# A perceiver layer on one core: in the feed-forward stage, the high part of a weight block against both halves of the tokens in one product of 512 columns

### What is the reference?

```python
def _silu_and_mul(gate_up):
    d = gate_up.shape[-1] // 2
    g, u = (gate_up[..., :d], gate_up[..., d:])
    return jax.nn.silu(g) * u
shared_out = _silu_and_mul(xf @ shared_w1.T) @ shared_w2.T
...
gate_up = jnp.einsum('th,eoh->teo', xf, w1)
act = _silu_and_mul(gate_up)
moe_out = jnp.einsum('te,tei,ehi->th', combine, act, w2)
return (moe_out + shared_out).reshape(B, S, Hd)
```

### What was edited?

The high and the low part of the tokens become the two halves of one tile, xn_both, side by side for each block of 128 features. The first projections run through project_wide: the high part of a weight block is multiplied with all 512 columns of both halves in one matmul, which fills a whole PSUM bank, and the low part with the 256 columns of the high half, added to the bank's first half. The vector engine then adds the bank's two halves (add_halves), for the gate into a tile of SBUF that the silu reads, for the up projection into the first half of the gate's bank. The order of the vector engine's work in a step changes accordingly.

```diff
--- before.py
+++ after.py
@@ -893,6 +893,15 @@
                              (t.xn_hi[:, k, :], t.xn_lo[:, k, :])) for k in range(KD)], True, True)
 
 
+def project_wide(pe, t, f, bank, w, s):
+
+    for k in range(KD):
+        at = slice(k * P, (k + 1) * P)
+        pe.matmul(bank[:, :], f.w_hi[:, s, w, at], t.xn_both[:, k, :, :].rearrange("p v s -> p (v s)"), start=k == 0, stop=False)
+        mm = pe.matmul(bank[:, 0:TOK], f.w_lo[:, s, w, at], t.xn_hi[:, k, :], start=False, stop=k == KD - 1)
+    return mm
+
+
 def accumulate(pe, t, f, hi, lo, s, last):
 
     for b in range(BATCH):
@@ -1654,6 +1663,7 @@
     gate_hi, up_hi, cols_hi = sem("ffn_gate_hi"), sem("ffn_up_hi"), sem("ffn_cols_hi")
     gate_lo, up_lo, cols_lo = sem("ffn_gate_lo"), sem("ffn_up_lo"), sem("ffn_cols_lo")
     gate_filled, silu_done, weighted, up_filled = (sem("ffn_" + x) for x in ("gate", "silu", "weighted", "up"))
+    gate_added, up_added = sem("ffn_gate_added"), sem("ffn_up_added")
     act_ready, act_hi, act_lo, summed, y_ready, stored = (
         sem("ffn_" + x) for x in ("act", "acthi", "actlo", "summed", "y", "stored"))
     GBK, UBK = (t.bank[4], t.bank[5]), (t.bank[6], t.bank[7])
@@ -1716,10 +1726,8 @@
                                ACT.Copy).then_inc(hi_done, 1)
 
             def silu(at):
-                act.wait_ge(gate_filled, at.times(1, 1))
-                if has(at, -2):
-                    act.wait_ge(weighted, at.times(1, -1))
-                act.activation(silu_of(at), GBK[at.par][:, 0:TOK], ACT.Silu).then_inc(silu_done, 1)
+                act.wait_ge(gate_added, at.times(1, 1))
+                act.activation(silu_of(at), f.gate[:, at.par, :], ACT.Silu).then_inc(silu_done, 1)
 
             def act_high(at):
                 act.wait_ge(act_ready, at.times(1, 1))
@@ -1767,15 +1775,19 @@
                 dve.tensor_tensor(f.w_lo[:, at.par, 0, :], f.wt[:, at.par, 0, :],
                                   f.w_hi[:, at.par, 0, :].bitcast(F32), ALU.subtract).then_inc(gate_lo, 1)
 
+            def add_halves(at, to, bank, filled, added):
+                dve.wait_ge(filled, at.times(1, 1))
+                dve.tensor_reduce(to, bank[:, :].rearrange("p (v s) -> p s v", v=2), AX.X, ALU.add).then_inc(added, 1)
+
             def weigh(at):
                 dve.wait_ge(silu_done, at.times(1, 1))
                 share = comb[:, bass.ds(at.pair(), 1), :].rearrange("p a s -> p (a s)")
                 dve.tensor_tensor(f.sgc[:, at.par, :], silu_of(at), share, ALU.mult).then_inc(weighted, 1)
 
             def activate(at):
-                dve.wait_ge(up_filled, at.times(1, 1))
+                dve.wait_ge(up_added, at.times(1, 1))
                 dve.wait_ge(weighted, at.times(1, 1))
-                dve.tensor_tensor(act_of(at), UBK[at.par][:, 0:TOK], f.sgc[:, at.par, :],
+                dve.tensor_tensor(act_of(at), GBK[at.par][:, 0:TOK], f.sgc[:, at.par, :],
                                   ALU.mult).then_inc(act_ready, 1)
 
             def act_low(at):
@@ -1785,11 +1797,15 @@
 
             def body(at):
                 if has(at, 0):
+                    add_halves(at, f.gate[:, at.par, :], GBK[at.par], gate_filled, gate_added)
+                if has(at, 2):
+                    turn_rows(at.after(2), 0, gate_lo, gate_turned)
+                if has(at, 0):
                     weigh(at)
                 if has(at, 2):
-                    turn_rows(at.after(2), 0, gate_lo, gate_turned)
                     turn_rows(at.after(2), 1, up_lo, up_turned)
                 if has(at, 0):
+                    add_halves(at, GBK[at.par][:, 0:TOK], UBK[at.par], up_filled, up_added)
                     activate(at)
                 if has(at, 1):
                     turn_cols(at.after(1))
@@ -1811,14 +1827,14 @@
             def gate(at):
                 pe.wait_ge(gate_lo, at.times(1, 1))
                 if has(at, -2):
-                    pe.wait_ge(silu_done, at.times(1, -1))
-                project(pe, t, f, GBK[at.par][:, 0:TOK], 0, at.par).then_inc(gate_filled, 1)
+                    pe.wait_ge(act_ready, at.times(1, -1))
+                project_wide(pe, t, f, GBK[at.par], 0, at.par).then_inc(gate_filled, 1)
 
             def up(at):
                 pe.wait_ge(up_lo, at.times(1, 1))
                 if has(at, -2):
                     pe.wait_ge(act_lo, at.times(1, -1))
-                project(pe, t, f, UBK[at.par][:, 0:TOK], 1, at.par).then_inc(up_filled, 1)
+                project_wide(pe, t, f, UBK[at.par], 1, at.par).then_inc(up_filled, 1)
 
             def add_up(at):
                 pe.wait_ge(cols_lo, at.times(1, 1))
@@ -1855,8 +1871,8 @@
         t = Tensors()
         sb = maker(whole, "t_")
         t.x_res = sb("x_res", [P, BATCH, DM])
-        t.xn_hi = sb("xn_hi", [P, KD, TOK], F32R)
-        t.xn_lo = sb("xn_lo", [P, KD, TOK], F32R)
+        t.xn_both = sb("xn_both", [P, KD, 2, TOK], F32R)
+        t.xn_hi, t.xn_lo = t.xn_both[:, :, 0, :], t.xn_both[:, :, 1, :]
         t.ident = sb("ident", [P, P])
         t.ones = sb("ones", [P, P])
         t.tri = sb("tri", [P, P])
@@ -2010,6 +2026,7 @@
             f.w_hi = sb("w_hi", [P, 2, 3, DM], F32R)
             f.w_lo = sb("w_lo", [P, 2, 3, DM], F32R)
             f.sgc = sb("sgc", [P, 2, TOK])
+            f.gate = sb("gate", [P, 2, TOK])
             f.a_hi = sb("a_hi", [P, 2, TOK], F32R)
             f.a_lo = sb("a_lo", [P, 2, TOK], F32R)
             f.wt = sb("wt", [P, 2, 3, DM])
```

### What did one profiled run look like?

The page is one execution under the profiler, slowest core; times in us unless marked ns, Lnnn a source line. Parts: engine busy times, 40 slices in busy tenths (PEclk is TensorE's granted clock), DMA queues, the critical chain, the costliest instruction groups (busy, mean ns, idle before and its releaser), DMA issues. The chain is left out here.

```text
span 2062.5 us, 35298 instructions
## 1 busy us (share of the span) xinstructions
PE 1957.8 (95%) x13432; PEld 1800.4 (87%) x13432; DVE 1243.6 (60%) x2235; ACT 902.7 (44%) x1367; POOL 870.8 (42%) x444
## 2 busy tenths in 40 slices
PE   7999999699999975999999969999999999999998
PEld 6989989588988964899999849999999999999998
DVE  5353443445344345777877656666666666666664
ACT  5343443334344343555555434444444444444442
POOL 0011111011112111555565426666666666666664
PEclk9999999899999996999999969999999999999999
DMA  7301111211111104454455189999999999999990
GB/s 219 98 31 41 37 46 42 80 54 31 42 36 37 42 21 115 130 146 142 144 143 140 56 149 211 224 187 189 188 198 182 188 188 191 189 197 187 186 188 21
DMA packets 335205, 254.56 MB, mean 123 GB/s; under 512 B 52244, under 2 KB 325718, under 8 KB 335032
## 3 DMA queue, kind: packets, MB, share of 16 engines
q1 hardware_dynamic: 335032, 252.25, 58.1%
HBM read 251.14 MB, written 1.05 MB: 122 GB/s over the span
## 5 line engine op out<-in xcount | busy, mean ns | idle before, releaser
L1698 POOL TENSOR_TENSOR f_w_lo<-f_wt,f_w_hi 128x1024 fp32r<-128x1024 f32 x198 | 539.7, 2726 | 309.9 <-ACT f_w_hi L1715 309.8
L70 PE MATMUL bank<-t_xn_hi,f_w_hi 128*128 128x256 f32 x1584 | 443.5, 280 | 2.2 <-DVE f_w_lo L1767 1.7
L72 PE MATMUL bank<-t_xn_hi,f_w_lo 128*128 128x256 f32 x1584 | 442.9, 280 | 0.0
L71 PE MATMUL bank<-t_xn_lo,f_w_hi 128*128 128x256 f32 x1584 | 442.9, 280 | 0.0
L1715 ACT ACTIVATE f_w_hi<-f_wt 128x1024 fp32r<-128x1024 f32 x297 | 314.1, 1058 | 78.1 <-DVE f_wt L1753 77.8
L70 PEld LDWEIGHTS bank<-t_xn_hi,f_w_hi 128*128 128x128 f32 x1584 | 299.0, 189 | 7.1 <-DVE f_w_lo L1767 2.4
L71 PEld LDWEIGHTS bank<-t_xn_lo,f_w_hi 128*128 128x128 f32 x1584 | 299.2, 189 | 3.7
L72 PEld LDWEIGHTS bank<-t_xn_hi,f_w_lo 128*128 128x128 f32 x1584 | 299.0, 189 | 0.0
L1753 DVE STREAM_TRANSPOSE f_wt<-f_nat 128x512 f32<-128x512 f32 x396 | 245.6, 678 | 9.0 <-PEq L1452 9.0
L1773 DVE TENSOR_TENSOR f_sgc<-bank,comb 128x256 f32<-128x256 f32 x99 | 42.0, 424 | 258.4 <-ACT bank L1722 253.7
L1722 ACT ACTIVATE bank<-bank 128x256 f32<-128x256 f32 x99 | 36.4, 368 | 333.0 <-PE bank L72 333.0
(11 more groups left out here) (290 smaller groups left out, 4722.3 us busy)
## 6 DMA issues: line engine op xcount, KB each, us to landing
f_nat<-in_L_ffn_w SPq DMA_DIRECT2D x352, 256.0 KB, 6.8
m_nat<-in_L_attn_in_proj_w SPq DMA_DIRECT2D x256, 128.0 KB, 2.9
f_nat_c<-in_L_ffn_w SPq DMA_DIRECT2D x64, 512.0 KB, 11.5
a_w_nat<-in_L_xattn_Wo SPq DMA_DIRECT2D x32, 512.0 KB, 3.7
m_nat_c<-in_L_attn_out_proj_w SPq DMA_DIRECT2D x32, 512.0 KB, 4.0
f_nat_c<-in_L_ffn_w SPq DMA_DIRECT2D x32, 384.0 KB, 8.3
f_nat<-in_L_ffn_shared_w SPq DMA_DIRECT2D x44, 256.0 KB, 10.2
a_p<-in_L_xattn_Wq SPq DMA_DIRECT2D x16, 512.0 KB, 5.6
```

Source lines behind the costliest of these rows:

```text
L70: pe.matmul(out, sh, mh, start=first and i == 0, stop=False)
L71: pe.matmul(out, sh, ml, start=False, stop=False)
L72: mm = pe.matmul(out, sl, mh, start=False, stop=last and i == n - 1)
L1698: pool.tensor_tensor(f.w_lo[:, at.par, w, :], f.wt[:, at.par, w, :], f.w_hi[:, at.par, w, :].bitcast(F32), ALU.subtract).then_inc(lo_done, 1)
```

### What were the times without the change?

| | before |
|---|---|
| median of three runs | 2067.05 us (2063.74 to 2067.7) |
| the profiled execution | 2064.28 us, span 2062.5 us |
| TensorE busy | 1957.8 us (95%) |
| vector engine busy | 1243.6 us (60%) |
| ScalarE busy | 902.7 us (44%) |
| GpSimd busy | 870.8 us (42%) |
| mean granted clock of TensorE | 0.977 |

### Did it help?

Change in run time: -0.23%.

The kernel after takes 2062.43 us in the median of 20 runs (2059.63 to 2067.32), the one before 2067.3 us in the median of the 20 runs beside them: ratio 0.9977, 95% interval 0.9971 to 0.9984, 4.9 us less. The forecast was 2057 us, 10 us less.

What follows compares the result with a forecast made beforehand. The prediction took TensorE to bound the feed-forward stage: 1584 blocks at 0.0065 us less give 10 us, the vector engine's added sums stay hidden, so 2067 - 10 = 2057 us, range 2048 to 2066.

Steps and rivals of the forecast that it cites:

- What bounds it: Feed-forward stage: TensorE sets the time, 721 matmuls filling 100.00 of 100 us, 8.32 us a step.
- The vector engine's sums: Two added sums per feed-forward step, 0.6 us each; vector engine at 6.9 of 8.3 us, so TensorE should not wait.
- the low part of the activations: act_low in each feed-forward step: would still end some 4 us before the second projection needs it.
- The way to slower: Sums reading PSUM pairs 256 elements apart take 1.6 us: step 8.9 us, total 2125 us; slower overall given 0.10.
- The saving per merged product: Gate and up projections: each block falls from 0.350 to 0.344 us, 0.0065 us less; 10 us over 1584 blocks.
- Its remark that the gain may shrink or double in the mixed order: First projections: the gain rests on a few ns per product and may shrink or double among mixed 512 and 256 columns.

Runs made afterwards that it cites:

- two wide, two narrow: The kernel after, with the projections' loop going over blocks in pairs, both 512-column products, then both 256-column ones: 2063.22 us, ratio 0.9979 to before.

### Why the forecast had the direction and the deciding engine right and the saving per product wrong

**What bounds it: right.** TensorE sets the time of the feed-forward stage. After the change it is busy for 100.00 of 100 us from 1500 to 1600 us at granted clock 1.00, and idle for 2.0 us in all ahead of the wide products.

**The vector engine's sums: right.** They were put at 0.6 us each and took 0.69 and 0.67; the engine's load was put at 6.9 us a step and is 84.75% of 8.307, 7.0 us; the low part of the activations was to be done some 4 us early and is done 3.8 us early. With the sums added to the old products the kernel took 2067.71 us, ratio 1.000 (0.9991 to 1.0009) to before, and its median step was the same 8347 ns. With the sums left out of the new one (and with them the product of high weights and low tokens) it took 2061.03 us, where the new one took 2062.43, and its median step was the same 8300 ns. The way to slower, a sum of 1.6 us because of its reads 256 elements apart, didn't come.

**The saving per merged product: the step that failed.** The forecast put a wide product at 0.227 us and a narrow one at 0.117, so 6.5 ns saved per block, 16 x 6.5 = 104 ns a step, 10 us. Measured: 50 ns a step, 4.9 us. The measured 2062.43 us lies in the stated range, 2048 to 2066, by the width of that range and not by a term of the sum. Where the rest went, from the starts in the two traces:

- Gate and up together fell from 5604 to 5567 ns, 37 instead of 104. In steady alternation a wide product takes 228.3 ns and a narrow one 118.3, together 346.7 (before: 350.2), not 343.7. That is 16 x 3 = 48 ns of the shortfall. The first three wide ones of each step take 237, 235 and 233 ns, another 20 ns.
- The second projection, which the diff doesn't touch, fell from 2753 to 2741 ns and gives 12 back. 37 + 12 = 49, the 50 but for rounding. But 2 to 3 of the 12 are not saved in every step: TensorE makes a single pause in this stretch, which is 0.2 us shorter in the kernel after and weighs on the mean. By the median step the saving is 47 ns, 4.7 us.

**The main cause of the measured outcome**: the gain is TensorE's alone, 3.5 ns per block once the alternation of a wide and a narrow product has settled, and no more, because a product of 512 columns has no price of its own that can be carried from one row to another. The runs show it. With all products at 512 columns, a row of 32 in the projections took 233.3 ns each on average, as much as two products of 256 (2 x 116.7), while the last five of the second projection in the same step took 226.7. With the eight wide products put first and the eight narrow ones behind, the wide ones took 234 ns, the second projection rose to 2787 ns, and the kernel took 2072.04 us, slower than before the change. With only the gate's projection wide, the projections gained 10 ns and the second projection lost 18 (24 by the medians), and the kernel took 2068.54 us, ratio 1.0007 (0.9996 to 1.0017). So in the all-wide row width gains nothing, and in the others the gain hangs on the order of wide and narrow. That the sequence sets the price is shown; why it does so isn't. In each run the step's length accounts for the time:

| what TensorE runs | gate + up, ns | second, ns | step, ns | median step, ns | 99 mean steps against before, us | median time against before in the same runs, us |
|---|---|---|---|---|---|---|
| before | 5604 | 2753 | 8357 | 8347 | | |
| after | 5567 | 2741 | 8307 | 8300 | -4.9 | -4.9 |
| old products, with the sums | 5604 | 2756 | 8360 | 8347 | +0.3 | -0.8 |
| after, without the sums | 5567 | 2737 | 8304 | 8300 | -5.2 | -7.5 |
| two wide, two narrow | 5560 | 2776 | 8336 | 8327 | -2.1 | -4.9 |
| eight wide, eight narrow | 5619 | 2787 | 8406 | 8400 | +4.8 | +3.5 |
| gate alone wide | 5594 | 2771 | 8365 | 8360 | +0.8 | +0.5 |
| all 44 products wide | 7471 | 2756 | 10227 | 10227 | +185.1 | +184.5 (one run) |

Single runs of one kernel lie some 3 us around their median, and the 95% intervals leave about 2 us either way in the last column; the step's figure lies inside the interval in each row that has one, for two wide and two narrow only just.

**The kernel before showed both prices.** The 0.227 us was taken from the feed-forward stage alone. The mixer's output projection, earlier in the same trace, runs the same 12 products of 512 columns through the same code into the same four banks, and there they stand at the higher price (start us, duration us; granted clock 1.00 from 1003 to 1008 us):

```profile
1005.00 0.39 PE L71 MATMUL bank<-m_w_lo,m_yn_hi 128*128 128x512 f32 x1
...
1007.33 0.39 PE L72 MATMUL bank<-m_w_hi,m_yn_lo 128*128 128x512 f32 x1
```

These starts are ten products apart: 2.33 us, 0.233 us each, and the mean lies between 233.1 and 233.7 ns in all 32 such rows. At 233.3 ns merging two products of 116.7 saves nothing, at 226.7 it saves 6.7. So by the rows of before the gain lay between nothing and some 10 us, and the forecast took the far end as its middle. Its remark that the gain may shrink or double in the mixed order was right in kind, but no row was given for it.

**Two slips in the reading, too.** The subtraction that gave 0.227 us, 8.32 - 48 x 0.117, is 2.70 and not 2.72 as it was written; 2.72 comes with 0.1167 us per 256-column product, the better value. And the 8.32 us came from 721 matmuls in a window of 100 us. A window also counts the matmuls that reach over its edges; from start to start the step was 8.357 us. By that, the 12 products of the second projection average 229.4 ns. This average would have given 4.0 ns per block, 6.3 us, 2060.7 us: nearer, though by chance in part, since it is the mean of slow and fast places of another sequence.

The Trainium skill, in "TensorE: Matmul & The Clock Gate", section "Back-to-back issue gap", gives an isolated start-to-start gap of N / 2.4 ns plus 2.5 ns for a warm TensorE. An estimate by that page: merging two products saves one such 2.5 ns, 4.0 us for 1584 blocks. The total comes near the measured 4.9 us, but the levels don't agree (109.2 and 215.8 ns by the page, 116.7 and 226.7 to 233.3 ns in these traces), nor does a fixed part per product (two of 256 columns took what one of 512 did in the all-wide row). The same section of the Trainium skill puts the spacing in a stream of weight loads and matmuls at about 131 ns for 512 columns; in these rows, each product with its own weight load, it is 226.7 to 233.3. Here the measurement decides.

**What stays open.** Why the same 512 columns take 226.7 ns at one place and 233.3 at another is not settled. In the feed-forward stage it isn't the other engines: with their work moved in time, the slow places stayed. It isn't the change of size: with all 44 products at 512 columns there were more slow ones, not none. It isn't the PSUM bank: with the second projection in one bank, and with the projections spread over four, every place kept its distance within 1 ns. It isn't the length of the weight load: with all products wide the loads take 187 to 188 ns at the cheap and at the dear places. Nor does the way in which operands repeat from product to product set it alone: the mixer's output projection repeats them as the feed-forward stage's second projection does, and stays at 233.3 ns where that one settles at 226.7. Between those two rows there differ what ran just before, where the tiles lie and what the other engines do in that stage; of these the first two were not tried by themselves at all, the third in the feed-forward stage only.

### What carries over to other kernels?

Where TensorE never idles and a change removes no columns, the gain is a few ns per instruction, and it hangs on the sequence: take the price from starts in a row of the same order, or else give the range that the rows show for that shape, in every stage of the trace: here settled rows at 226.7 and at 233.3 ns, which is as wide as the 6.5 ns that were to be gained. Look for the answer in the stretches that the diff doesn't touch as well: the second projection moved between 2737 and 2787 ns (medians 2734 and 2782) by what ran before it. Compare median steps beside mean ones, since a single pause of 0.7 us shifted the mean of 82 steps by 9 ns. To divide a window's time by its count of matmuls is off by those that overlap its edges, 3 of 721 here; subtract starts.

### What did the runs show of the hardware?

- One 512-column fp32r product with its own weight load, at granted clock 1.00: 226.7 or, on average, 233.3 ns in a settled row, 224 to 241 ns on the way from one to the other; a 256-column one 116.7 ns in a row, 118.3 ns alternating with a wide one.
- After a switch of pattern TensorE needs several products to settle: five after the row of 256 columns in the kernel before, three wide ones in the gate after the change, seven where all are wide. Apart from a single pause the pattern is the same from step to step within 1 or 2 ns, and in kernels whose other engines run otherwise.
- The sum of a bank's halves on the vector engine, read in pairs 256 elements apart, took 0.67 to 0.69 us for 128x512 to 128x256, beside 0.40 to 0.42 us for a product of two 128x256 operands.
